# Attention in a decoder layer: TensorE's order of scores, values and row maxima by pairs of key tiles

### Which function is being tuned?

```python
q = (latents @ Wq.T).reshape(b, q_len, H, HD)
k = (hidden @ Wk.T).reshape(b, s_len, KV, HD)
v = (hidden @ Wv.T).reshape(b, s_len, KV, HD)
...
scale = 1.0 / jnp.sqrt(jnp.asarray(HD, q.dtype))
scores = jnp.einsum('bkgqd,bksd->bkgqs', q, k) * scale
attn = jax.nn.softmax(scores.astype(jnp.float32), axis=-1).astype(q.dtype)
out = jnp.einsum('bkgqs,bksd->bkgqd', attn, v)
```

### Which lines change?

TensorE makes the scores of two key tiles, t and t+1, and then the values of two tiles, where it made one and one. The groups of row maxima stand behind the values of a pair: behind the tiles 1, 3, 5 and 7, where they stood behind 0, 2, 5 and 7. The transposes stand right behind the scores of tile 10, where they stood behind the values that followed them. The other engines' programs are as they were.

```diff
-    MAX_AT = (0, 2, 5, 7)
+    MAX_AT = (1, 3, 5, 7)
...
-            for t in range(ST):
-                if hd == 0:
-                    banks_free(t)
-                scores(hd, t)
-                if ST * hd + t >= LAG:
-                    values(ST * hd + t - LAG)
-                if t in MAX_AT and hd + 1 < NHD:
-                    maximum(pe, hd + 1, MAX_AT.index(t))
-                if t == 10 and hd + 1 < NHD:
-                    transposes(pe, hd + 1)
+            for t in range(0, ST, 2):
+                for i in range(t, t + 2):
+                    if hd == 0:
+                        banks_free(i)
+                    scores(hd, i)
+                    if i == 10 and hd + 1 < NHD:
+                        transposes(pe, hd + 1)
+                for n in range(ST * hd + t - LAG, ST * hd + t - LAG + 2):
+                    if n >= 0:
+                        values(n)
+                if t + 1 in MAX_AT and hd + 1 < NHD:
+                    maximum(pe, hd + 1, MAX_AT.index(t + 1))
```

### What does the profiler show before the change?

The page is one execution under the profiler, slowest core; times in us unless marked ns, Lnnn a source line. Parts: engine busy times, 40 slices in busy tenths (PEclk is TensorE's granted clock), DMA queues, the critical chain, the costliest instruction groups (busy, mean ns, idle before and its releaser), DMA issues. The chain is left out here.

```text
span 3096.8 us, 35600 instructions
## 1 busy us (share of the span) xinstructions
PE 2862.2 (92%) x11962; PEld 2036.7 (66%) x11962; DVE 2395.9 (77%) x2147; ACT 1575.7 (51%) x2679; POOL 1702.7 (55%) x952
## 2 busy tenths in 40 slices
PE   8997688898888988999999999989979999999998
PEld 7882344343222356888888888867768888887886
DVE  6568999999999967434777777765798888885567
ACT  4449555555665543214888888862332333334443
POOL 0004999999999933404888888851025444430034
PEclk9995799999989999999999999999989999999999
DMA  4228876766865753332111111215235555557654
GB/s 150 83 79 270 273 193 167 181 166 149 262 199 139 197 230 110 109 117 69 37 34 34 37 36 36 69 51 189 78 129 190 181 179 186 183 182 262 192 175 154
DMA packets 217400, 445.83 MB, mean 144 GB/s; under 512 B 33677, under 2 KB 47757, under 8 KB 215117
## 3 DMA queue, kind: packets, MB, share of 16 engines
q1 hardware_dynamic: 179502, 390.73, 40.6%
q10 hardware_dynamic: 37728, 52.96, 5.3%
HBM read 313.45 MB, written 130.15 MB: 143 GB/s over the span
## 5 line engine op out<-in xcount | busy, mean ns | idle before, releaser
L1842 POOL TENSOR_TENSOR at_p_lo<-at_p,at_p_hi 128x512 fp32r<-128x512 f32 x384 | 513.5, 1344 | 263.1 <-ACT at_p_hi L1754 250.5
L716 POOL TENSOR_TENSOR scan_dbx<-scan_u,scan_b_bc 128x1024 f32<-128x1024 f32 x256 | 596.1, 2361 | 0.0
L885 ACT ACTIVATE mamba_ps<-scan_dt,scan_a_neg 128x512 f32<-128x512 f32 (+1 forms) x512 | 332.0, 680 | 313.0 <-DVE scan_g L903 288.0
L914 DVE TENSOR_TENSOR_SCAN mamba_ps<-mamba_ps,scan_dbx 128x1024 f32<-128x1024 f32 x195 | 439.9, 2282 | 5.0 <-ACT mamba_ps L887 3.7
L1781 DVE TENSOR_REDUCE at_neg_max<-heads_ps 128x1 fp32r<-128x1536 f32 x128 | 225.0, 1757 | 143.5 <-PE heads_ps L1852 141.7
L108 PE MATMUL ff_ps<-ff_x_hi,ff_w_hi 128*128 128x512 f32 x784 | 310.2, 396 | 17.2 <-DVE ff_u L2457 7.1
L109 PE MATMUL ff_ps<-ff_x_lo,ff_w_hi 128*128 128x512 f32 x784 | 308.3, 393 | 0.0
L110 PE MATMUL ff_ps<-ff_x_hi,ff_w_lo 128*128 128x512 f32 x784 | 308.1, 393 | 0.0
L2681 POOL TENSOR_TENSOR ff_raw<-ff_raw,ff_scale 128x2048 f32<-128x2048 f32 x28 | 102.4, 3656 | 341.8 <-DMA ff_raw<-in_w 341.8
L1750 ACT ACTIVATE at_p<-heads_ps 128x512 f32<-128x512 f32 x384 | 228.0, 594 | 117.6 <-PE heads_ps L1876 94.6
L1754 ACT ACTIVATE at_p_hi<-at_p 128x512 fp32r<-128x512 f32 x384 | 242.9, 633 | 12.3
(11 more groups left out here) (295 smaller groups left out, 6939.5 us busy)
## 6 DMA issues: line engine op xcount, KB each, us to landing
scan_dt<-dt SPq DMA_DIRECT2D x120, 256.0 KB, 4.9
scan_u<-u SPq DMA_DIRECT2D x120, 256.0 KB, 7.8
ff_raw<-in_w SPq DMA_DIRECT2D x56, 512.0 KB, 4.9
ff_down_ar<-ac SPq DMA_DIRECT2D x98, 256.0 KB, 2.8
ff_down_hr<-hc SPq DMA_DIRECT2D x98, 256.0 KB, 2.7
ff_act_w<-in_w SPq DMA_DIRECT2D x14, 1024.0 KB, 7.5
hc<-ff_act_t SPq DMA_DIRECT2D x56, 256.0 KB, 6.2
ac<-ff_act_v SPq DMA_DIRECT2D x56, 256.0 KB, 5.9
```

Of the source, the lines that this page charges most:

```text
L716: nc.gpsimd.tensor_tensor(dbx[n % SL][:].rearrange("p (h l) -> p h l", h=2), u[it % 2][:, c:c + 2], b_bc[b][:, k // 2].unsqueeze(1).to_bro ...
L885: nc.scalar.activation(at[:, h * L + h:(h + 1) * L], dt[it % 2][:, c, h:L], ACT.Exp, scale=a_neg[:, it % IT, e:e + 1]).then_inc(a_ready, 1)
L914: nc.vector.tensor_tensor_scan(out[:], ps_a[n % SA], dbx[n % SL][:], 0.0, ALU.mult, ALU.add).then_inc(scanned, 1)
L1842: nc.gpsimd.tensor_tensor(p_lo[n % NSL][:], p[n % NSL][:], f32(p_hi[n % NSL][:]), ALU.subtract).then_inc(p_lo_done, 1)
```

### How fast was the old version?

| | before |
|---|---|
| median of three runs | 3098.91 us |
| profiled execution | 3098.26 us |
| its span | 3096.8 us |
| granted TensorE clock, mean of the span | 0.966 |
| PE busy in the span | 2862.2 us (92%) |
| VectorE busy | 2395.9 us (77%) |
| ScalarE busy | 1575.7 us (51%) |
| GpSimd busy | 1702.7 us (55%) |
| the scores of the attention (first and last start) | 1430.2 to 2062.9 us |

### What was expected?

TensorE was taken to bound the attention stage; 30 heads losing 0.95 us each made 28 us, with 1 us at most given back by small waits, for a forecast of 3126 us, range 3114 to 3134.

### Did it help?

Run time went up by 0.93%.

The changed kernel took 3129.19 us, the median of four runs (3126.61 to 3129.69). The kernel before was run once more beside it (3097.37 us), and the median of its four runs is 3098.14 us. The ratio is 1.0093 (95% interval 1.008 to 1.0105): 31.05 us slower.

A forecast was written before the change was run, and what follows sets the result against it.

The forecast's parts named there:

- What bounds the stage: Attention stage: TensorE is the limit, busy 99.97 of 100 us, so reordering gains only small waits and loses new ones.
- The chain on VectorE: Attention, VectorE: everything from the second reduction on comes 1.40 us later; the third ends 0.86 us after TensorE wants the banks.
- The size: Attention, heads 1 to 30: each loses 0.95 us by the late fourth group of maxima, 28 us in all.
- The restart: Attention, fourth group of maxima: TensorE needs about 0.1 us to start again after its wait, within 0.95 us a head.
- No second wait: Attention, transposes: the fourth reduction ends at 1765.72 and they start near 1766.0, so they do not wait.
- The pairs: Attention, scores and values two tiles at a time: score banks have slack, exponentials getting 2.8 us for a pair.
- small waits: Attention, TensorE: the reordering gives back 1 us at most through them.
- The other side: Attention: reciprocal and third reduction don't hold the fourth group, score and query-row waits shrink, 3097 us; chance within 0.2%: 0.05.

### Why was the prediction right?

**The cause.** The time was lost because the second group of row maxima was put one key tile later, while the fourth stayed. VectorE reduces that group, then makes the reciprocals of the last head's sums, then reduces the third group, and TensorE may write the fourth group into the shared PSUM banks only after that. In the kernel before, the third reduction ended 0.54 us before the fourth group was to start; one key tile is 1.40 us. With nothing else moved than this second group the kernel took 3131.57 us (ratio 1.0095, interval 1.0073 to 1.0116), as slow as with the whole change (3129.19 us, 1.0093). With the pairs of scores and values kept and the maxima put back behind the scores of tiles 0 and 2 and behind tiles 5 and 7, it took 3099.07 us (0.9994, 0.9983 to 1.0005).

**What bounds the stage: right.** The prediction read TensorE as the limit of the attention, busy for 99.97 of 100 us. The changed kernel showed 96.07 of 100 at the same granted clock of 1.00, with 30 new waits of TensorE for VectorE's reduction, and nothing absorbed them: 30 heads took 629.08 us for 598.92, and the whole kernel 31.05 us more.

**The chain on VectorE: right.** It was said that everything from the second reduction on would come 1.40 us (one tile of six matmuls) later, against a margin of 0.54 us. In the changed kernel the third reduction ended at 1797.83 us where the fourth group was due at 1796.93, so 0.90 us late for 0.86 foretold. The Trainium skill, page "VectorE: DVE Perf Modes", section "First, the fixed hardware budget", says that VectorE makes a reciprocal by a repeated divide step in the pipe that its other operations use. The trace doesn't show these steps, but what the instruction takes: 3.37 us for 32x512 elements, where the three multiplications of the same shape in the division take 2.12 us together.

**The size: nearly right.** 0.95 us a head were estimated, 30 times, and 28 us in all. Measured in the trace: 0.90 us until the reduction's end, 0.05 us until TensorE goes on, and 0.10 us more in the three matmuls of the group, 1.05 us. The heads grew by 1.01 us (20.90 for 19.89). The restart is the term that was a little small: about 0.15 us in place of 0.1. The 30 heads make 30.2 us of the 31.05 us measured; the other 0.9 us lie outside them and are less than the spread of the runs (3126.61 to 3129.69). The predicted 3126 us are 3.2 us below the 3129.19 measured, inside the range.

**No second wait: right.** The transposes were expected near enough behind the fourth reduction to start without waiting. They started 0.38 us after its end, where about 0.3 us were foretold.

**The pairs: right that they cost nothing, their gain a little undersized.** It was said that the score banks have slack, since a pair leaves 2.8 us for two exponentials, and that small waits give back 1 us at most. In the changed kernel the scores waited for the exponentials once, for 0.2 us. With the pairs and the maxima put back a head took 19.84 us for 19.89, and 30 heads 597.2 us for 598.9, a gain of 1.7 us where 1 us was the most that was granted. In the time of the whole kernel this can't be told from nothing (0.9983 to 1.0005). No run tells which of the small differences between matmuls makes up the 1.7 us.

**The other side.** The strongest way to no change was that the reciprocal and the third reduction would turn out not to hold the fourth group. With the reductions first and the reciprocal and the division behind them, TensorE's order as changed, the fourth group waited in none of the 30 heads and the kernel took 3110.54 us: so they do hold it. That this was not 3098 us has for the most part a cause of its own. The work moved behind the reductions met the split of the next keys in 7 heads, and the next head's first reduction came too late for its second group: those heads took 21.64 us for 20.19, 7 x 1.45 = 10.2 us. As the other 23 were about 0.04 us shorter, 30 heads took 9.2 us more, of the 11.7 us above the kernel before; for the 2.5 us outside them no run shows a cause. An experiment that moves work on an in-order engine has to be costed in the heads with extra work too; that was left out when its time was forecast.

### What carries over to other kernels?

When matmuls whose result another engine must drain are regrouped, write down that engine's own order and carry the delay along it to the next place where TensorE needs the same banks. What counts is the margin there (0.54 us here) against the shift (1.40 us), not the even spacing of the groups: spacing them evenly took away the room that the long reciprocal between two reductions needed. The engine may stand idle before the delayed group (3.14 us with only the second group moved) and still be late behind it; its mean busy share, 74 of 100 us before the change, doesn't show this.

### What did the runs show of the hardware?

When TensorE had waited for VectorE's reduction in a stream of matmuls that otherwise follow each other every 0.23 us, the group of three behind the wait took 0.96 to 0.98 us in place of 0.86 in the changed kernel, besides the 0.05 us between the reduction's end and the group's start. A wait thus cost about 0.15 us more than the lateness of what it waited for, and 30 of them make 4.5 us.
